# Slot numbers for the adjacency one-hots kept in fp32 instead of bf16

### What is the reference?

```python
h = relu(layernorm(x))
hx = einsum('ni,rio->rno', h, weight)            # 8 relations
x = x + sqrt(.5) * segment_sum(hx[edge_type, src], dst) + bias + sqrt(.5) * (h @ loop_weight)

h = relu(layernorm(x))                           # GraphSAGE, 4 steps
msum = segment_sum(h[src], dst)                  # "mean", "gcn": plain sums over the edges
h = h @ W_self + (msum / clip(deg, 1)) @ W_neigh + b
hmax = segment_max(relu(h @ W_pool + b_pool)[src], dst)
...
```

### What was edited?

The two arrays of slot numbers that the comparison reads, `lo_of` and `hi_of`, are kept in fp32 instead of bf16. They take twice the space and lie at another place of `acc`. The iota that they are compared with, and the one-hots that come out, stay bf16.

```diff
-        lo_of, hi_of = [acc[:, 11800 + k * SW // 2:11800 + (k + 1) * SW // 2].bitcast(BF16)
-                        .rearrange("p (w n) -> p w n", w=WINDOWS) for k in range(2)]
-        assert slots0 + 3 * SW <= after_keys and after_keys + 2 * EC + P <= 11800 and 11800 + SW <= T * HID
+        keys0 = T * HID - 2 * SW
+        lo_of, hi_of = [acc[:, keys0 + k * SW:keys0 + (k + 1) * SW].rearrange("p (w n) -> p w n", w=WINDOWS) for k in range(2)]
+        assert slots0 + 3 * SW <= keys0
```

### Where does the old version spend its time?

How to read it: one execution, slowest core, us unless ns; L and a number is a source line. 1 busy time by engine, 2 the same in 40 slices (tenths; PEclk the granted TensorE clock), 3 DMA queues, 4 the chain that set the end, 5 groups by cost and what they waited for, 6 DMA issues and landing times.

```text
span 2826.9 us, 32362 instructions
## 1 busy us (share of the span) xinstructions
PE 2006.9 (71%) x10926; PEld 1294.1 (46%) x10926; DVE 1620.8 (57%) x2929; ACT 540.1 (19%) x1100; POOL 1518.3 (54%) x1487
## 2 busy tenths in 40 slices
PE   3988555555770999872799999988999516446465
PEld 2544233344320878531344444434888305334354
DVE  7791376664344778315777777756021655656654
ACT  1333223332211633220000000012001211001100
POOL 0005787777776333127777777730001677777763
PEclk9999855556885999996899999999999657777787
DMA  3223646666445789336777777743333334444452
GB/s 116 113 89 120 219 130 173 165 163 168 143 131 133 277 291 334 126 127 197 223 231 223 223 224 224 223 114 115 102 101 109 93 102 132 144 150 125 147 132 86
DMA packets 245586, 454.97 MB, mean 161 GB/s; under 512 B 118028, under 2 KB 148244, under 8 KB 238641
## 3 DMA queue, kind: packets, MB, share of 16 engines
q0 software_dynamic: 88016, 283.11, 33.7%
q1 hardware_dynamic: 63646, 111.60, 11.5%
q10 hardware_dynamic: 93764, 58.28, 6.8%
HBM read 358.46 MB, written 94.48 MB: 160 GB/s over the span
## 4 chain that ended last, share of the span: by engine, by line
PE 31%; POOL 9%; DVE 5%; DMA 5%; issue 4%; DVEq 1%; ACT 0%; SPq 0%; ACTq 0%
PE ps_o L1369 14%; POOL G L786 9%; PE ps_o L1417 5%; DMA G<-table,idx 4%; PE ps_T L1349 3%; PE ps_T L1352 3%; PE ps_T L1417 2%; DVE acc L1750 2%; DVE H L2164 1%; DVE acc L1756 1%; DVE acc L1786 1%; PE ps_m L1453 1%; PE ps_T L1494 1%; PE ps_o L1475 1%; DMA G<-table_hp,idx 1%
## 5 line engine op out<-in xcount | busy, mean ns | idle before, releaser
L786 POOL DMA_INDIRECT G<-table,idx x832 | 850.0, 1022 | 258.6 <-issue 216.3
L1756 DVE TENSOR_TENSOR acc<-acc,G 128x256 f32 (+1 forms) x832 | 465.6, 560 | 313.4 <-DMA G<-table,idx 182.7
L786 POOL DMA_INDIRECT G<-table_hp,idx x416 | 440.6, 1059 | 166.4 <-issue 81.9
L1369 PE MATMUL ps_o<-x,wreg 128*128 128x512 bf16 x1875 | 410.7, 381 | 4.0 <-DVE x L2023 4.0
L1750 DVE SCALAR_TENSOR_TENSOR acc<-G,wt,acc 128x256 f32 x416 | 201.5, 484 | 216.6 <-DMA G<-table,idx 150.1
L1369 PEld LDWEIGHTS ps_o<-x,wreg 128*128 128x128 bf16 x1875 | 184.0, 98 | 234.6 <-issue 15.2
L1417 PE MATMUL ps_o<-acc,G 128*128 128x256 bf16 x1700 | 265.6, 274 | 0.0
L718 POOL DMA_INDIRECT table<-H,node_of x25 | 24.0, 961 | 319.0 <-ACT H L1116 318.7
L1196 PE MATMUL ps_o<-wreg,tile_T 128*128 128x512 f32 x400 | 180.9, 606 | 0.0
L1245 PE MATMUL ps_o<-wreg 128*128 128x100 bf16 x588 | 117.8, 370 | 87.8 <-DVE wreg L1867 87.8
L1417 PEld LDWEIGHTS ps_o<-acc,G 128*128 128x128 bf16 x1700 | 167.4, 98 | 20.3
(11 more groups left out here) (295 smaller groups left out, 3001.6 us busy)
## 6 DMA issues: line engine op xcount, KB each, us to landing
table<-G ACTq DMA_DIRECT2D x25, 1024.0 KB, 3.9
wreg<-adj_ranked SPq DMA_DIRECT2D x63, 384.0 KB, 4.5
G<-table,idx POOLq DMA_INDIRECT x832, 2.9
adj<-wreg ACTq DMA_DIRECT2D x13, 800.0 KB, 5.4
adj_ranked<-G SPq DMA_DIRECT2D x25, 416.0 KB, 7.8
G<-adj_ranked SPq DMA_DIRECT2D x25, 416.0 KB, 3.1
wreg<-adj_ranked SPq DMA_DIRECT2D x25, 416.0 KB, 5.4
adj<-acc ACTq DMA_DIRECT2D x12, 800.0 KB, 5.9
```

The source lines that it names most:

```text
L786: po.indirect_dma_start(out=gathered(width, h, u), out_offset=None, in_=table, in_offset=bass.IndirectOffsetOnAxis(ap=idx[:, kind, r:r + 1 ...
L1369: mm = pe.matmul(sum_bank(j, t)[:, :], piece_of(m, n, z - a)[:, b, (t - a) * P:(t - a + 1) * P], set_part(SETS[j][n - 1 - b], k), start=b ...
L1756: return ve.tensor_tensor(view[:, t, :], view[:, t, :], row, ALU.max if kind == "max" else ALU.add)
```

### How long did it take before?

| | before |
|---|---|
| runs, us | 2829.22, 2830.98, 2836.01 |
| median, us | 2830.98 |
| profiled execution, time / span, us | 2828.99 / 2826.9 |
| TensorE busy | 2006.9 us, 71% |
| VectorE busy | 1620.8 us, 57% |
| GpSimd busy | 1518.3 us, 54% |
| VectorE in 330 to 640 us | 203.99 of 310 us |
| GpSimd in 330 to 640 us | 244.60 of 310 us |
| line 1867 (one-hots) | 104 instructions, 109.4 us busy |

### What was expected?

GpSimd's gathers were taken to set layer 0's 22.6 us turns; with slower comparisons both VectorE and GpSimd need about 26 us. About 3.5 us more over 13 turns, 46 us, gave 2877 us, range 2858 to 2896 us.

### What happened to the run time?

Change in run time: +1.6%.

The kernel with the change takes 2875.73 us (median of 4 runs, 2874.45 to 2879.14), the kernel before 2832.07 us (median of 4, 2829.22 to 2836.01). The ratio is 1.016, 95% interval 1.0145 to 1.0174: slower by 43.7 us.

A forecast was written before the change was run, and what follows sets the result against it.

The forecast's parts named there:

- The comparison loses its double rate: Layer 0's one-hot comparisons on VectorE: with one fp32 operand, a pair takes about 3.9 us instead of 2.1.
- VectorE's turn of about 26 us: Layer 0's turns: four comparison pairs at 15.6 us plus sixteen adds at 10.3 us, without the short waits for TensorE.
- GpSimd comes out alike, one gather a comparison, 25.6 us: Layer 0's gathers: eight held during comparisons in 15.6 us, eight more in 10.0 us.
- GpSimd sets a pace of 22.6 us before the change, and 3.5 us more a turn over 13 turns make 46 us: Layer 0's turns: GpSimd's gathers set 22.6 us; growth of about 3.5 us a turn, nearly all reaching the kernel's end.
- A longer lead of GpSimd gives back a few us: End of layer 0's adds, which the next gathers wait for: GpSimd's lead may return a few of the 46 us.
- The way to no slowdown, that the mixed comparison keeps its rate: Layer 0's comparisons: bf16 second operand and output keep the rate; turn 22.6 us, time 2831 us; chance within 0.3% 0.06.

### Why the prediction came out as it did

The main cause of the 43.7 us: with the slot numbers in fp32 each one-hot comparison takes 2.29 and 1.82 us instead of 1.22 and 0.99 us. In each of the 13 turns that build the count matrix VectorE makes eight comparisons and adds the rows of sixteen gathers, which GpSimd issues. The longer comparisons lengthen the turn from 22.6 to 26.3 us on both engines at once. VectorE's own work (15.8 us of comparisons and 10.5 us of adds) fills it. So does GpSimd's, since a gather that comes during a comparison is held to its end and takes 0.8 us more: eight gathers in 16.3 us and eight in 10.0 us. Leaving the numbers in bf16 at the new place gave 2831.7 us against 2832.5 us before, so the type is all of it. In the changed kernel, halving VectorE's adds gave 2879.4 us, leaving out two of a turn's sixteen gathers 2880.9 us, and both together 2851.6 us: each engine alone holds the turn.

- **The comparison loses its double rate.** Forecast from a long fp32 addition: 1.07 ns a column, 3.9 us a pair of comparisons. Measured: 15.83 us for four pairs, 3.96 us each. One fp32 operand of three tensors is enough. The Trainium skill, page "VectorE: DVE Perf Modes", section "What auto-detection actually checks", wants every tensor 16-bit for the doubled two-source rate; this trace agrees, 2287 ns against 1222 ns for 2048 columns.
- **VectorE's turn of about 26 us.** Right: 26.3 us, with no wait for TensorE left.
- **GpSimd comes out alike, one gather a comparison, 25.6 us.** Right in kind, 0.7 us short: the eight held gathers take 16.3 us rather than 15.6 us. A held gather ended 0.8 us after the comparison did, and the 15.6 us left this out. The Trainium skill, page "SBUF — State Buffer", section "Who interferes with whom", says that a VectorE instruction with two SBUF inputs contends with a GpSimd instruction that reads SBUF; the gathers of 1.43 to 2.44 us beside these comparisons, against 0.95 us beside none, agree.
- **GpSimd sets a pace of 22.6 us before the change, and 3.5 us more a turn over 13 turns make 46 us.** The time came out near this, 43.7 us, partly by luck. The step that failed is "The turn grows by about 3.5 us, over 13 turns 46 us". The stage grew by 55 us, from 284.5 to 339.4 us, or 4.2 us for each of 13 turns. A turn of the steady state grew by 3.7 us. The first one grew by 5.7 us, from 21.1 to 26.8 us: before the change it was set by VectorE's work and its short waits for TensorE, and not by GpSimd's 22.6 us, as VectorE waited for no gather in the stage before 401.52 us. Two things that the sum did not subtract brought the result back: the lead of GpSimd, next, and a start of the stage 3.4 us earlier (356.21 instead of 359.62 us). Why it began earlier isn't shown; with two gathers a turn left out and the same fp32 numbers it began at 360.18 us, so the type of the numbers alone doesn't make it.
- **A longer lead of GpSimd gives back a few us.** Right in kind; it was 7.9 us. Behind the last comparison 193 gathers remained instead of 198. So 51.5 us at the last comparison became 43.6 us at the first gather of the next stage, and that reached the end of the kernel.
- **The way to no slowdown, that the mixed comparison keeps its rate.** It did not: 2287 ns instead of 1222 ns.

A rule of one gather per pair of comparisons, used to forecast what either comparison would cost by itself, was too coarse. With fp32 only for the 2048-column comparison the kernel took 2875.9 us, with fp32 only for the 1600-column one 2849.1 us, where the rule gave 2896 and 2888 us. The direction held: converting one of the two cost 43 of the 44 us by itself, because a gather held by a long comparison finished during the short one, and the next met the next long one.

### What carries over to other kernels?

Before widening an operand, look at which instructions have all their tensors 16-bit: here one fp32 input doubled a comparison whose other input and output stayed bf16. When an instruction of one engine gets longer, count also what the other engine can't do meanwhile, in whole instructions and not in busy time. Here GpSimd lost 0.5 to 0.95 us for every gather that met an fp32 comparison in steady step (1.43 and 1.90 us against 0.95 us). Where two engines tie, a cut to either one gains nothing, and only a run with both cuts gets time back: 24 us here, where either cut by itself got none.

### What did the runs show of the hardware?

- The length of a held gather depends on how comparisons follow each other. Beside fp32 comparisons of 2.3 and 1.8 us there is one gather a comparison (1.43 and 1.90 us each in turn). With a 2.3 us comparison followed by a 1.0 us one, gathers of 2.80 us appear, each from 0.3 us after the start of a long one to 0.8 us after its end, while the short one runs. So 12.8 us of such comparisons let five gathers through, and 15.8 us of all-long ones eight.
- Whether a gather was held went with its start, to within 0.06 us of the comparison's. In all eight traces, each of the 632 gathers that started 0.06 us or more into a comparison ended 0.81 to 0.84 us after the end of a comparison. Before the change, for example, the 1.73 us gather at 543.21 us met a comparison that had begun at 543.13 us. The 13 gathers that started up to 0.03 us after the start of a comparison were not held and took 0.95 us, as at 572.94 us beside a comparison from 572.92 us. All 13 are from the kernel with fp32 for the 2048-column comparison alone. None started between 0.03 and 0.06 us.
